# A gated recurrence with a mixture of experts: x loaded four chunks ahead and before the weight spread, weights in three loads, the second chunk's transposes in a later slot

### Which function is being tuned?

```python
def layernorm(x): return (x - mean(x)) / sqrt(var(x) + 1e-5)      # over the last axis, 128 wide

def attn(x, W_hg, W_out):                     # x [32, 256, 128]
    hidden, gate = split(x @ W_hg, 2)         # 256 wide each
    log_coeffs = -softplus(gate)
    log_values = log(relu(hidden) + 0.5) + log_sigmoid(gate)
    h = heinsen_associative_scan_log(log_coeffs, log_values)      # h_t = (1-z) h_(t-1) + z (relu(hidden)+0.5), z = sigmoid(gate)
    return h @ W_out

def ffn(x, Wr, Wg, Wu, Wd, Sg, Su, Sd):       # 16 experts, 64 wide, the best 2 per token
    shared = silu(x @ Sg) * (x @ Su) @ Sd     # 128 wide
    p, i = top_k(softmax(x @ Wr), 2)
    cw = zeros([tokens, 16]).at[token, i].add(p)
    routed = sum over e of (silu(x @ Wg[e]) * (x @ Wu[e]) @ Wd[e]) * cw[:, e]
    return routed + shared

xn = layernorm(x)
out = x + attn(xn) * silu(ffn(xn))            # 8192 tokens
```

### What was edited?

- x of a chunk is loaded four chunks ahead instead of two, in the queue before the spread instead of behind it; the first four chunks' x stand before the first spread.
- The weights come in three loads on ScalarE's queue (router, recurrence and shared expert in one; gate; up) and one on SyncE's (all the down weights) instead of nine. They are staged in the second buffer of the spread, no longer in prod.
- In chunk 0 the next chunk is transposed in slot 3 instead of 1, with its routing two or three slots later; the last two routing steps come in the last slot. The first chunk's routing weights are transposed in slot 3 instead of 2.
- GpSimd makes the low half of the up weights in four quarters, instead of VectorE; ScalarE makes their high half before chunk 0 and not in its slot 1.
- TensorE runs 19 warm-up products instead of 24.

```diff
--- before.py
+++ after.py
@@ -19,7 +19,9 @@
 LAG = 3
 LAG0 = 6
 QLAG0 = 5
-WARM = 24
+WARM = 19
+LATE = 3
+CW0 = 4
 
 
 class Chunk:
@@ -40,14 +42,12 @@
         return self.i * (16 * times) + 16 * times
 
 
-def recurrent_moe_block(nc, x, xT, W_hg, W_out, Wr, Wg, Wu, Wd, Sg, Su, Sd, out, S):
+def recurrent_moe_block(nc, x, xT, W_front, W_gate, W_up, W_down, out, S, E, F):
     T, D = x.shape
-    E = Wr.shape[1]
-    F = Wg.shape[1] // E
     NCH = T // CT
     NB = E * F // P
     SEQS = CT // S
-    assert D == P and NB + 1 == NF and NCH % 2 == 0 and NCH >= 4 and CT % S == 0
+    assert D == P and NB + 1 == NF and NCH % 2 == 0 and NCH >= 8 and CT % S == 0
 
     x_tiles = x.rearrange("(c t p) d -> c p t d", p=P, t=TT)
     xT_tiles = xT.rearrange("d (c n) -> c d n", n=CT)
@@ -124,8 +124,8 @@
         ffn_gate = sb("ffn_gate", [P, CT])
         sg = sb("sg", [P, CT])
 
-        stage = prod[:, :, :].rearrange("p k n -> p (k n)")
-        assert at <= NF * CT
+        stage = cw[:, 1].rearrange("p b n -> p (b n)")
+        assert at <= NB * CT
 
         psum = lambda name: ctx.enter_context(nc.psum_tensor(name, [P, CT], F32))
         p_gate = [psum("p_gate0"), psum("p_gate1")]
@@ -136,8 +136,8 @@
         p_cw = psum("p_cw")
 
 
-        s_w = {name: sem(f"w_landed_{name}") for name, _ in WCOLS + DCOLS}
-        s_hi_w, s_lo_w = sem("weights_hi"), sem("weights_lo")
+        s_w = {name: sem(f"w_landed_{name}") for name in ("front", "g", "u", "down")}
+        s_hi_w, s_lo_w, s_lo_u = sem("weights_hi"), sem("weights_lo"), sem("up_weights_lo")
         s_const0, s_const = sem("ident_zeroed"), sem("constants_ready")
 
         s_xin, s_xres, s_stored = sem2("x_landed"), sem2("residual_landed"), sem2("out_stored")
@@ -165,15 +165,15 @@
         CONSTS = 8
         ROUTER_STEPS = 9
 
-        def chunks(engine, chunk, end=None):
+        def chunks(engine, chunk, last_pairs=1):
 
             chunk(Chunk(0, 0), 0)
             chunk(Chunk(0, 1), 1)
-            with engine.Fori(1, NCH // 2 - 1) as i:
+            with engine.Fori(1, NCH // 2 - last_pairs) as i:
                 chunk(Chunk(i, 0), None)
                 chunk(Chunk(i, 1), None)
-            chunk(Chunk(NCH // 2 - 1, 0), NCH - 2)
-            chunk(Chunk(NCH // 2 - 1, 1), NCH - 1)
+            for c in range(NCH - 2 * last_pairs, NCH):
+                chunk(Chunk(c // 2, c % 2), c)
 
         def has(c, d):
 
@@ -186,36 +186,30 @@
 
         def view(name, n):
             return stage[:, off[name]:off[name] + n]
-
-        def down_view(name, n):
-            return w_down[:, down_at[name]:down_at[name] + n]
 
         @block.sync
         def _(sp):
             def load_x(ch):
-                if isinstance(ch.i, int) and ch.i == 0:
-                    pass
-                else:
+                if not isinstance(ch.i, int) or ch.i > 0:
                     sp.wait_ge(s_norm, ch.at(-2).n(1, 1))
-                c = ch.i * 2 + ch.par
-                sp.dma_start(x_in[:, ch.par], x_tiles[c]).then_inc(s_xin[ch.par], 16)
+                sp.dma_start(x_in[:, ch.par], x_tiles[ch.i * 2 + ch.par]).then_inc(s_xin[ch.par], 16)
 
             load_x(Chunk(0, 0))
-            sp.dma_start(view("g", NB * P), Wg).then_inc(s_w["g"], 16)
-            sp.dma_start(view("u", NB * P), Wu).then_inc(s_w["u"], 16)
+            sp.wait_ge(s_w["front"], 16)
             load_x(Chunk(0, 1))
-            sp.dma_start(down_view("o", NH * P), W_out).then_inc(s_w["o"], 16)
-            sp.dma_start(down_view("sd", P), Sd).then_inc(s_w["sd"], 16)
-            sp.dma_start(down_view("d", NB * P), Wd).then_inc(s_w["d"], 16)
+            sp.wait_ge(s_w["u"], 16)
+            sp.dma_start(w_down[:, :], W_down).then_inc(s_w["down"], 16)
+            load_x(Chunk(1, 0))
+            load_x(Chunk(1, 1))
 
             def chunk(ch, c):
-                if has(c, 2):
-                    load_x(ch.at(2))
                 if has(c, -2):
                     sp.wait_ge(s_stored[ch.par], ch.at(-2).dma())
                 sp.dma_start(x_out[:, ch.par], xT_tiles[ch.i * 2 + ch.par]).then_inc(s_xres[ch.par], 16)
                 if has(c, -1):
                     store(ch.at(-1))
+                if has(c, 4):
+                    load_x(ch.at(4))
                 if has(c, 1):
                     spread(ch.at(1), has(c, -1))
 
@@ -242,7 +236,7 @@
                           .then_inc(landed[ch.par], 16)
 
             spread(Chunk(0, 0), False)
-            chunks(sp, chunk)
+            chunks(sp, chunk, 2)
             last = Chunk(NCH // 2 - 1, 1)
             sp.wait_ge(s_tadd, 1)
             sp.dma_start(out_tiles[NCH - 1][:, HALVES[0]], x_out[:, last.par, HALVES[0]]).then_inc(s_tail, 16)
@@ -275,6 +269,11 @@
 
             rstd_of(Chunk(0, 0))
             rstd_of(Chunk(0, 1))
+            pool.wait_ge(s_hi_w, len(WCOLS))
+            for h in range(4):
+                w = slice(off["u"] + h * NB * P // 4, off["u"] + (h + 1) * NB * P // 4)
+                nc.gpsimd.tensor_tensor(w_lo[:, w], stage[:, w], w_hi[:, w].bitcast(F32), ALU.subtract)\
+                  .then_inc(s_lo_u, 1)
 
             def chunk(ch, c):
                 if has(c, 2):
@@ -284,16 +283,15 @@
 
         @block.scalar
         def _(act):
-            act.dma_start(view("r", E), Wr).then_inc(s_w["r"], 16)
-            act.dma_start(view("hg", 4 * P), W_hg).then_inc(s_w["hg"], 16)
-            act.dma_start(view("s", P), Sg).then_inc(s_w["s"], 16)
-            act.dma_start(stage[:, off["s"] + P:off["s"] + 2 * P], Su).then_inc(s_w["s"], 16)
+            act.dma_start(stage[:, 0:off["g"]], W_front).then_inc(s_w["front"], 16)
+            act.dma_start(view("g", NB * P), W_gate).then_inc(s_w["g"], 16)
+            act.dma_start(view("u", NB * P), W_up).then_inc(s_w["u"], 16)
 
             def split_hi(names):
 
                 for name, cols in WCOLS:
                     if name in names:
-                        act.wait_ge(s_w[name], 32 if name == "s" else 16)
+                        act.wait_ge(s_w[name if name in s_w else "front"], 16)
                         nc.scalar.activation(w_hi[:, off[name]:off[name] + cols], view(name, cols), ACT.Copy)\
                           .then_inc(s_hi_w, 1)
 
@@ -352,14 +350,14 @@
             x_hi(first)
             split_hi(("g",))
             copy_lgT(first)
+            split_hi(("u",))
 
             def chunk(ch, c):
-                late = 1 if c == 0 else 0
+                late = LATE if c == 0 else 0
                 for k in range(SLOTS):
                     if c == 0 and k == 1:
                         router_silus(ch)
-                        split_hi(("u",))
-                    if c == 0 and k == 3:
+                    if c == 0 and k == CW0:
                         copy_cwT(ch, False)
                     if k == late and has(c, 1):
                         x_hi(ch.at(1))
@@ -367,7 +365,7 @@
                         copy_lgT(ch.at(1))
                     if k == 3 and has(c, -1):
                         ffn_silu(ch.at(-1))
-                    if k == 5 and has(c, 1):
+                    if k == 5 + late and has(c, 1):
                         router_silus(ch.at(1))
                     if k < NH:
                         rec_in(ch, k)
@@ -537,27 +535,24 @@
             ln_stats(second)
             ln_stats_landed(second)
             ln_mean_var(second)
-            split_lo(("g",))
             router_sum(first)
             router_sum_landed(first)
-            normalise(second, range(TT // 2), True)
+            split_lo(("g",))
             router_max(first)
             router_index(first)
-            normalise(second, range(TT // 2, TT), False)
+            normalise(second, range(TT), True)
             for link in (router_mask, router_masks_joined, router_inverse, router_exp, router_total, router_select,
                          router_weights):
                 link(first)
 
             def chunk(ch, c):
                 ahead, ahead2, behind = has(c, 1), has(c, 2), has(c, -1)
-                late = 1 if c == 0 else 0
+                late = LATE if c == 0 else 0
                 for k in range(SLOTS):
                     if k == late and ahead:
                         x_lo(ch.at(1))
                     if k in (1, 2):
                         rec_scan(ch, k - 1)
-                    if c == 0 and k == 1:
-                        split_lo(("u",))
                     if k == 3 and behind:
                         gate_out(ch.at(-1))
                     if k == 5 and behind:
@@ -567,16 +562,17 @@
                     if k >= NH:
                         gated(ch, k)
 
-                    if k == 3 and ahead:
+                    r = k - late
+                    if r == 3 and ahead:
                         router_sum(ch.at(1))
                         router_sum_landed(ch.at(1))
-                    if k == 5 and ahead:
+                    if r == 5 and ahead:
                         router_mask(ch.at(1))
```

(36 more changed lines are left out.)

### Where does the old version spend its time?

How to read it: one execution, slowest core, us unless ns; L and a number is a source line. 1 busy time by engine, 2 the same in 40 slices (tenths; PEclk the granted TensorE clock), 3 DMA queues, 4 the chain that set the end, 5 groups by cost and what they waited for, 6 DMA issues and landing times.

```text
span 468.0 us, 6242 instructions
## 1 busy us (share of the span) xinstructions
PE 439.3 (94%) x1632; PEld 287.7 (61%) x1632; DVE 347.6 (74%) x985; ACT 201.5 (43%) x376; POOL 25.9 (6%) x45
## 2 busy tenths in 40 slices
PE   7764999999999999999999999999999899999996
PEld 6543656666566566656656666665666566666663
DVE  4834788787686977768697777869777686978664
ACT  3712533626344362634436263433626344362621
POOL 1101001010010101001010100001010010100000
PEclk9795999999999999999999999999999999999999
DMA  6073270733709073470907336190733609072550
GB/s 230 1 161 68 64 165 23 168 83 96 152 20 210 22 166 83 95 144 29 209 22 163 87 95 154 28 199 22 168 81 96 137 28 215 24 162 66 114 115 22
DMA packets 33196, 48.98 MB, mean 105 GB/s; under 512 B 2336, under 2 KB 12320, under 8 KB 33184
## 3 DMA queue, kind: packets, MB, share of 16 engines
q1 hardware_dynamic: 32464, 48.31, 45.3%
q10 hardware_dynamic: 720, 0.53, 0.4%
HBM read 44.11 MB, written 4.72 MB: 104 GB/s over the span
## 4 chain that ended last, share of the span: by engine, by line
PE 41%; DMA 32%; SPq 7%; DVE 4%; issue 3%; ACT 3%; ACTq 0%; DVEq 0%
DMA x_in<-in_x 27%; PE p_ffn L710 13%; SPq L241 6%; PE p_gate L627 5%; DMA cw_scratch<-cwT 5%; PE p_lin L627 5%; PE p_gate L629 4%; PE p_gate L628 4%; PE p_lin L629 4%; PE p_lin L628 4%; ACT silu_g L324 2%; DVE stats L391 1%; DVE prod L455 1%; PE p_rec L720 1%; ACT cwT L341 1%
## 5 line engine op out<-in xcount | busy, mean ns | idle before, releaser
L710 PE MATMUL p_ffn<-prod,w_down 128*128 128x512 f32 x288 | 148.0, 598 | 0.1
L627 PE MATMUL p_gate<-xT_hi,w_hi 128*128 128x512 f32 x176 | 124.2, 706 | 17.6 <-ACT silu_g L324 17.6
L324 ACT ACTIVATE silu_g<-p_gate 128x512 f32<-128x512 f32 x144 | 84.1, 593 | 118.7 <-PE p_gate L629 106.8
L445 DVE TENSOR_TENSOR prod<-p_lin,silu_g 128x512 f32<-128x512 f32 x144 | 97.9, 680 | 15.4 <-PE p_lin L629 12.3
L455 DVE TENSOR_TENSOR prod<-prod,cw 128x512 f32<-128x512 f32 x128 | 86.4, 677 | 2.4 <-DVE lg L460 1.2
L627 PE MATMUL p_lin<-xT_hi,w_hi 128*128 128x512 f32 x176 | 71.8, 408 | 0.0
L627 PEld LDWEIGHTS p_gate<-xT_hi,w_hi 128*128 128x128 f32 x176 | 33.7, 192 | 59.8 <-issue 32.5
L629 PE MATMUL p_gate<-xT_hi,w_lo 128*128 128x512 f32 x176 | 70.4, 400 | 0.0
L628 PE MATMUL p_gate<-xT_lo,w_hi 128*128 128x512 f32 x176 | 70.0, 398 | 0.0
L628 PE MATMUL p_lin<-xT_lo,w_hi 128*128 128x512 f32 x176 | 69.8, 396 | 0.0
L629 PE MATMUL p_lin<-xT_hi,w_lo 128*128 128x512 f32 x176 | 69.8, 396 | 0.0
(11 more groups left out here) (63 smaller groups left out, 359.5 us busy)
## 6 DMA issues: line engine op xcount, KB each, us to landing
cw<-cw_scratch SPq DMA_DIRECT2D x64, 512.0 KB, 8.3
x_in<-in_x SPq DMA_DIRECT2D x16, 256.0 KB, 10.6
x_out<-in_xT SPq DMA_DIRECT2D x16, 256.0 KB, 10.4
out_xT<-x_out SPq DMA_DIRECT2D x15, 256.0 KB, 2.0
prod<-in_Wg SPq DMA_DIRECT2D x1, 512.0 KB, 5.7
prod<-in_Wu SPq DMA_DIRECT2D x1, 512.0 KB, 6.8
w_down<-in_Wd SPq DMA_DIRECT2D x1, 512.0 KB, 7.3
cw_scratch<-cwT SPq DMA_DIRECT2D x16, 32.0 KB, 1.8
```

The lines of the kernel that those rows point to most:

```text
L324: nc.scalar.activation(silu_g[:, par], p_gate[par][:, :], ACT.Silu).then_inc(s_silu, 1)
L445: nc.vector.tensor_tensor(prod[:, f], p_lin[par][:, :], silu_g[:, par], ALU.mult).then_inc(s_p, 1)
L627: nc.tensor.matmul(acc, w_hi[:, w], hi, start=start, stop=False)
L710: nc.tensor.matmul(p_ffn[:, :], w_down[:, at0:at0 + P], prod[:, f], start=f == 0, stop=f == NF - 1)\
```

### How long did it take before?

| | before |
|---|---|
| time, median of 3 runs | 469.24 us (467.78 to 471.26) |
| profiled execution | 469.81 us, span 468.0 us |
| TensorE busy | 439.3 us, 94% |
| VectorE busy | 347.6 us, 74% |
| ScalarE busy | 201.5 us, 43% |
| GpSimd busy | 25.9 us, 6% |
| DMA moved | 48.98 MB |

### Faster or slower?

Run time went down by 4.3%.

The changed kernel takes 448.99 us (median of 4 runs, 448.79 to 449.20) against 469.26 us; the ratio is 0.9566, 95% interval 0.9529 to 0.9602. That is 20.3 us less. The profiled execution's span is 447.0 us.

The account below looks back on a forecast made before the run. TensorE was taken to bound the kernel, with the gain where it stops: 14.5 us at the start and 6 us in the middle, 20.5 us off 469.24, gave 448.5 us, range 443 to 456.

Parts of the forecast that it names:

- 14.5 us from the start: First chunk: the second chunk's transposes, begun at 52.40 us before, should begin near 38, saving 14.5 us.
- 6 us from the middle: Middle chunks: TensorE's 6.9 us idle on the SiLU behind VectorE's waits for x, counted nearly whole, 6 us.
- the 10.5 us stop: First chunk: TensorE's 10.52 us idle before a gate product goes once x is loaded before any spread.
- 10.5 and 2 us: First chunk: the stop's 10.5 us go, and the lower granted clock after it should return another 2 us.
- The second chunk's transposes in slot 3 instead of 1: First chunk: transposing in the fourth slot removes most of a 3 us stop, but VectorE and ScalarE leave perhaps 1.5 us.
- The wait for the routing weights: End of first chunk: the second chunk's router ends only in the last slot, so TensorE waits about 2 us.
- GpSimd's share: First chunk: taking the up weights' low half off VectorE frees 1.2 us.
- The first slot: Kernel start: fewer warm-up products and one front load start it about 1 us sooner.
- The way to slower: 14 chunks: spread lands late for the weighting, 2 us lost each; with GpSimd's low half late, 478 us; slower over 1%: 0.02.

### Why the total came out right and its parts did not

**The main cause is the earlier place of x in the queue.** Before, SyncE issued a chunk's x behind the four loads of the spread (2 MB in all), and it landed 10.6 us after its issue at the median; put in front of them and two chunks sooner, it lands in 2.7 us. With that alone the kernel took 444.85 us against 470.53 us beside it, 25.7 us less; with everything else of the change and x left where it was, it took 471.31 us. VectorE reads x in the middle of a chunk, in program order, so the products behind it waited, and TensorE with them. The Trainium skill, "DMA: Bandwidth & Descriptors", section "Queues, rings and completion order", says that each DMA engine consumes the descriptors of a ring in ring order; the 10.6 and 2.7 us agree. The two halves of the move, sooner and in front of the spread, went together in every run. Of the place alone there is only an estimate: the 7.9 us between the two landing times are more than the 3.4 us of VectorE's longest wait for x in the middle.

**The forecast total, 448.5 us against 448.99 us measured, is right by two errors that cancel.** The prediction expected 14.5 us from the start (its terms, as listed, add up to 14.2) and 6 us from the middle. Measured from the start times of the chunks, it was 8.85 us and 12.1 us. The 8.85 us are 13.5 us from x, less 4.6 us that the rest of the change took back in the first chunk and 0.1 us of a later first slot. That the total came out within 0.5 us is luck.

**The middle was mis-sized, at half.** The step was to take TensorE's listed idle time behind the SiLU, 6.9 us over 11 waits, for what the wait costs. Measured, a middle chunk fell from 27.31 to 26.30 us, 12.1 us over twelve, and moving the loads of the middle was worth the same when tried apart: 456.94 us with x early at the start alone, 444.85 us with all of it. The list is short because a matmul's end is modelled: a slot in which TensorE stood took 3.41 us from start to start instead of 2.25, with 0.78 us of the 1.16 listed.

**At the start, the 10.5 us stop went as predicted.** Moving x for the third and fourth chunk alone shortened the first chunk from 40.82 to 27.28 us: 13.5 us, the listed stop and about 3 us more. Some 2 us of that fit the products behind the stop: eleven of them, from 41.81 to 46.21 us, mostly started 0.43 us apart instead of 0.23 (granted clock 0.68, between its two levels, from 40 to 50 us; with x moved it was 1.00, the upper level, from 30 us on). The wait at the second chunk's transposes was 0.6 us shorter as well, 2.4 us. The prediction put 10.5 and 2 us on this.

**The second chunk's transposes in slot 3 instead of 1: predicted to gain about 1.5 us, measured as a loss.** The prediction saw that VectorE would be the limit, and still let a later place on TensorE gain time. With x early, transposes in slot 3 left a first chunk of 31.84 us, and back in slot 1 28.17 us; 448.99 us became 445.73. Slot 5 begins at 27.49 us in the one and 27.80 in the other, so the 3.04 us stop at the transposes only moved: with slot 3 it is 1.12 us at the transposes and 3.39 us at a product of slot 4, both behind VectorE. What is new lies behind slot 5. The routing of the second chunk on VectorE, which goes with the transposes, begins at 32.97 us instead of 28.22, VectorE idles 1.98 and 1.80 us in between, and TensorE then waits 2.20 us for the routing weights. One slot less of delay for the routing took 1.6 us off the first chunk; the other 2.1 us were not divided further. With x in its old place and the rest of the change made, slot 3 included, no cost shows, the first chunk being 39.96 us against 40.82; a wait of 10.23 us for x lay there.

**The wait for the routing weights was sized right, 2 us predicted and 2.20 us measured, but was not all that the later routing costs.** The prediction's sum had no term for VectorE's idle time ahead of it.

**GpSimd's share shortens nothing.** The prediction took 1.2 us, the length of the split of the up weights on VectorE. With the split back on VectorE the first chunk took 31.54 us, 0.3 us less. VectorE's normalise of the second chunk, 1.10 us alone, took 1.95 us beside GpSimd's subtraction.

**The first slot does not begin sooner.** The prediction counted 1 us for fewer warm-up products and one front load; the first gate product began at 11.71 us against 11.58, and the first x, now loaded beside one larger load, was waited for until 5.05 us instead of 3.96. Other kernels with the old loads began it at 12.20 and 12.85 us, so the loads' own effect is not resolved.

**The way to slower did not come.** It had the spread land late for the weighting, at 2 us a chunk; after the change TensorE has no listed wait from 43 to 444 us, and every middle chunk took 26.30 us against 27.31 before.

### What carries over to other kernels?

A small load that an in-order engine needs should be issued ahead of a large one in the same queue, as soon as its buffer is free. Here that gave 25.7 us, the whole gain, and the other parts of the change took 4 us of it back, so parts are worth timing apart. Size a stall of TensorE by the time from start to start against an undisturbed slot, not by its listed idle time. Where VectorE was the limit, moving TensorE's work later only moved the wait, and what VectorE does behind that work came late as well, at 3 to 4 us.

### What had not been expected of the hardware

VectorE and GpSimd held each other up. VectorE's normalise of four 128x128 tiles took 1.95 us while GpSimd subtracted 128x256 pieces, and 1.10 us in the kernel where GpSimd had no such work. The pieces (line 275 of the changed kernel), of which the first ran beside a VectorE subtraction:

```profile
L275 POOL TENSOR_TENSOR w_lo<-cw,w_hi x4: 727/799/1586, 13.6 to 16.7; 128x256 fp32r<-128x256 f32 x4
```

The shortest took 0.73 us and the longest, the first, 1.59 us. With the transposes back in slot 1 the first piece began 0.55 us before the VectorE subtraction and took 0.73 us; the second, which ran beside it, took 1.71 us, and the subtraction 1.26 us. The Trainium skill, "SBUF — State Buffer", section "SBUF: two separate sides", says that the two engines share a port pair under an exclusive lock, against a VectorE instruction in a two-port mode or with two SBUF inputs; both cases here fit it: the normalise with its 0.85 us more, and the VectorE subtraction, which in the changed kernel had begun first and took 1.22 us with and without GpSimd's pieces beside it. That the normalise runs in such a mode is not shown by these runs.
